# Whole-unit weight transfers, and two more units multiplied in plain float32, in a transformer block of three sublayers

### Which function is being tuned?

```python
x = layernorm(x + attn(x))          # retention: silu(x @ qkv.T), decay-weighted scores, RMS norm, sigmoid gate, @ out_w.T
x = layernorm(x + xattn(x, ctx))    # 32 query heads, 8 kv heads, rotary positions, mask, softmax, @ Wo
x = layernorm(x + ffn(x))           # silu(x @ gate) * (x @ up) @ down, int32 weights times a scale
```

### What was edited?

Every unit is loaded by one transfer with one semaphore per slot. Units 0 and 1 come in four pieces of one 128-row chunk each (256 KB) and units 2 and 3 in two pieces, with a semaphore for each piece. The last output unit of the first attention (`("out", 7)`) and of the cross-attention (`("outx", 7)`) join `WHOLE`: their `w_hi`, `w_lo`, `y_hi` and `y_lo` steps are left out, and they are multiplied in plain float32, with `y` itself or a float32 copy of it (`yx_full`) as the other operand. The counts of the semaphores follow.

```diff
-WHOLE = {UNIT["q", 0], UNIT["k", 0]}
+WHOLE = {UNIT[name] for name in (("q", 0), ("k", 0), ("out", GROUPS - 1), ("outx", GROUPS - 1))}
 SPLIT = [n for n in range(len(UNITS)) if n not in WHOLE]
+COPIED = [n for n in range(len(UNITS)) if n not in WHOLE or n >= FFN_START]
+PIECES = {0: [slice(k, k + 1) for k in range(KC)], 1: [slice(k, k + 1) for k in range(KC)],
+          2: [slice(0, 2), slice(2, 4)], 3: [slice(0, 2), slice(2, 4)]}
...
-    def wait_loaded(eng, n, h):
-        eng.wait_ge(raw_in[n % RING][h], 16 * (n // RING + 1))
+    def wait_loaded(eng, n, k):
+        if n in PIECES:
+            j = [rows.start <= k < rows.stop for rows in PIECES[n]].index(True)
+            eng.wait_ge(piece_in[n][j], 16)
+        else:
+            eng.wait_ge(raw_in[n % RING], 16 * (n // RING + (n % RING not in PIECES)))
...
-                for h, rows in enumerate(halves(n)):
-                    if n >= RING and h == 0:
-                        sp.wait_ge(unit_used, n - RING + 1)
+                if n >= RING:
+                    sp.wait_ge(unit_used, n - RING + 1)
+                for j, rows in enumerate(PIECES.get(n, [slice(0, unit_shape(n)[0])])):
                     dst = slot_rows(raw, n, rows)
...
-                    sp.dma_start(dst, src).then_inc(raw_in[n % RING][h], 16)
+                    sp.dma_start(dst, src).then_inc(piece_in[n][j] if n in PIECES else raw_in[n % RING], 16)
...
             def z_hi(g):
                 wait_out_of_turn(act, ("z", g))
+                if is_whole(("out", g)):
+                    return
...
+                if is_whole(("outx", i)):
+                    nc.scalar.activation(yx_full[i % len(yx_hi)][:, :, :], heads_of(y_ps), ACT.Copy)\
+                        .then_inc(yx_full_done, 1)
+                    return
                 nc.scalar.activation(yx_hi[i % len(yx_hi)][:, :, :], heads_of(y_ps), ACT.Copy).then_inc(y_hi_done, 1)
...
             def z_lo(g):
-                dve.wait_ge(y_hi_done, g + 1)
+                if is_whole(("out", g)):
+                    return
+                dve.wait_ge(y_hi_done, splits_before("out", g) + 1)
...
             def yx_lo_of(i):
-                dve.wait_ge(y_hi_done, GROUPS + i + 1)
+                if is_whole(("outx", i)):
+                    return
...
+                    if n in PIECES and n in WHOLE:
+                        wait_loaded(pe, n, rows.start + m)
                     ins = nc.tensor.matmul(bank, left, right, start=(first and m == 0),
```

More of the change, by code:

```diff
@@ L106, with is_whole, splits_before, wholes_before @@
 FFN_START = UNIT["f_gate", 0]
-WHOLE = {UNIT["q", 0], UNIT["k", 0]}
+WHOLE = {UNIT[name] for name in (("q", 0), ("k", 0), ("out", GROUPS - 1), ("outx", GROUPS - 1))}
 SPLIT = [n for n in range(len(UNITS)) if n not in WHOLE]
+COPIED = [n for n in range(len(UNITS)) if n not in WHOLE or n >= FFN_START]
+PIECES = {0: [slice(k, k + 1) for k in range(KC)], 1: [slice(k, k + 1) for k in range(KC)],
+          2: [slice(0, 2), slice(2, 4)], 3: [slice(0, 2), slice(2, 4)]}
+def is_whole(name):
+    return UNIT[name] in WHOLE
+def splits_before(kind, g):
+    return sum(not is_whole((kind, i)) for i in range(g))
+def wholes_before(kind, g):
+    return g - splits_before(kind, g)
+OUT_SPLITS = splits_before("out", GROUPS)
 LO_STEPS = [UNIT[name] for name in (("v", 1), ("gate", 1), ("v", 6), ("gate", 6), ("kx", 0), ("kx", 0))]
@@ L156, in build @@
     w_hi = sb("w_hi", [P, RING, KC * DIM], FP32R)
+    w_cast = sb("w_cast", [P, RING, KC * DIM], over="w_hi")
     x_raw = sb("x_raw", [P, KC, SEQ])
@@ L211, in build @@
     yx_hi = [sb(f"yx_hi{n}", [P, GROUP, SEQ], FP32R, over="decay_sb", skip=2 * n) for n in range(OUT_LAG - 1)]
+    yx_full = [sb(f"yx_full{n}", [P, GROUP, SEQ], over="decay_sb", skip=2 * n) for n in range(OUT_LAG - 1)]
     yx_lo = [sb(f"yx_lo{n}", [P, GROUP, SEQ], FP32R, over="decay_sb", skip=2 * n + 1) for n in range(OUT_LAG - 1)]
@@ L235, in build @@
     consts_in, table_in, norm_w_in, scales_in = (sem(n) for n in ("consts_in", "table_in", "norm_w_in", "scales_in"))
-    raw_in = [[sem(f"raw_in{s}_{h}") for h in range(2)] for s in range(RING)]
+    raw_in = [sem(f"raw_in{s}") for s in range(RING)]
+    piece_in = {n: [sem(f"piece_in{n}_{j}") for j in range(len(PIECES[n]))] for n in PIECES}
     stored = sem("stored")
@@ L257, in build @@
     y_lo_done = sem("y_lo_done")
+    yx_full_done = sem("yx_full_done")
     onehot_done = sem("onehot_done")
@@ L366, in hi_of @@
             def hi_of(n, h):
-                if n in WHOLE:
+                if n not in COPIED:
                     return
-                wait_loaded(act, n, h)
                 rows = halves(n)[h]
+                wait_loaded(act, n, rows.start)
                 src = slot_rows(raw, n, rows)
                 src = src.bitcast(INT32) if n >= FFN_START else src
-                nc.scalar.activation(slot_rows(w_hi, n, rows), src, ACT.Copy).then_inc(hi_done, 1)
+                dst = slot_rows(w_cast if n in WHOLE else w_hi, n, rows)
+                nc.scalar.activation(dst, src, ACT.Copy).then_inc(hi_done, 1)
             next_half = [0]
@@ L606, in lo_of @@
                     return
-                dve.wait_ge(hi_done, 2 * SPLIT.index(n) + h + 1)
+                dve.wait_ge(hi_done, 2 * COPIED.index(n) + h + 1)
                 rows = halves(n)[h]
@@ L640, in scale_z @@
                 wait_turned(dve, ("z", g))
-                if g >= 1:
-                    dve.wait_ge(y_lo_done, g)
+                if g >= 1 and is_whole(("out", g - 1)):
+                    wait_used(dve, ("out", g - 1))
+                elif g >= 1:
+                    dve.wait_ge(y_lo_done, splits_before("out", g))
                 heads = slice(g * GROUP, (g + 1) * GROUP)
@@ L823, in yx_lo_of @@
             def yx_lo_of(i):
-                dve.wait_ge(y_hi_done, GROUPS + i + 1)
+                if is_whole(("outx", i)):
+                    return
+                dve.wait_ge(y_hi_done, OUT_SPLITS + splits_before("outx", i) + 1)
                 n = i % len(yx_hi)
@@ L904, in wait_unit @@
             def wait_unit(n, h):
-                if n in WHOLE:
-                    wait_loaded(pe, n, h)
+                if n in WHOLE and n >= FFN_START:
+                    pe.wait_ge(hi_done, 2 * COPIED.index(n) + h + 1)
+                elif n in WHOLE:
+                    wait_loaded(pe, n, halves(n)[h].start)
                 else:
@@ L920, in products @@
                     some = slice(0, rows_of(k))
-                    hi, lo, full = (slot_rows(t, n, rows)[some, k - rows.start, :] for t in (w_hi, w_lo, raw))
+                    whole = w_cast if n >= FFN_START else raw
+                    hi, lo, full = (slot_rows(t, n, rows)[some, k - rows.start, :] for t in (w_hi, w_lo, whole))
                     if n in WHOLE:
@@ L956, in output @@
                 n, g = UNIT[name], name[1]
-                pe.wait_ge(y_lo_done, g + 1 + (GROUPS if name[0] == "outx" else 0))
-                hi, lo = (yx_hi, yx_lo) if name[0] == "outx" else (y_hi, y_lo)
-                y_parts = (None, hi[g % len(hi)], lo[g % len(lo)])
+                cross = name[0] == "outx"
+                if not is_whole(name):
+                    pe.wait_ge(y_lo_done, (OUT_SPLITS if cross else 0) + splits_before(name[0], g) + 1)
+                elif cross:
+                    pe.wait_ge(yx_full_done, wholes_before("outx", g) + 1)
+                else:
+                    wait_out_of_turn(pe, ("z", g))
+                hi, lo = (yx_hi, yx_lo) if cross else (y_hi, y_lo)
+                y_parts = (yx_full[g % len(yx_full)] if cross else y, hi[g % len(hi)], lo[g % len(lo)])
                 for h in (0, 1) if half is None else (half,):
@@ L1086, in cross_times_v @@
                     wait_out_of_bank(pe, ("vx", i // GROUP))
-                pe.wait_ge(gated, GROUPS) if i == 0 else pe.wait_ge(y_lo_done, GROUPS + i)
+                if i == 0:
+                    pe.wait_ge(gated, GROUPS)
+                elif is_whole(("outx", i - 1)):
+                    pe.wait_ge(yx_full_done, wholes_before("outx", i))
+                else:
+                    pe.wait_ge(y_lo_done, OUT_SPLITS + splits_before("outx", i))
                 nc.tensor.matmul(y_ps[:, :], vx[:, i, :], p_t[:, :, :], start=True, stop=True).then_inc(y_done, 1)
```

### What does the profiler show before the change?

One profiled execution on the slowest core, in us unless ns is written; L12 is line 12 of the kernel. 1 busy time (PEld: TensorE's weight loads), 2 busy tenths in 40 slices (PEclk: granted clock), 3 DMA queues, 4 the chain that ended last, 5 costly groups with the idle time before them and its releaser, 6 DMA issues.

```text
span 293.9 us, 3601 instructions; the slowest of 8 cores (285.4 to 293.9 us)
## 1 busy us (share of the span) xinstructions
PE 261.2 (89%) x1234; PEld 204.8 (70%) x1234; DVE 239.2 (81%) x308; ACT 210.2 (72%) x352; POOL 0.4 (0%) x5
## 2 busy tenths in 40 slices
PE   5886998995899999999999986989599999999991
PEld 3354777784788888888888864667477676658981
DVE  2038687983978989889997999999999999769944
ACT  6747786865786969879896979276777675849730
POOL 0000000000000000000000000000000000000000
PEclk9799999999599999999999999899779999999998
DMA  6999999999999999999999999265447777374000
GB/s 114 309 261 328 321 292 353 339 275 321 294 287 340 308 321 319 298 357 289 337 362 305 272 336 308 110 224 207 143 144 224 233 259 219 119 228 170 2 0 36
DMA packets 21329, 73.19 MB, mean 249 GB/s; under 512 B 2624, under 2 KB 3008, under 8 KB 21312
## 3 DMA queue, kind: packets, MB, share of 16 engines
q1 hardware_dynamic: 21312, 72.97, 78.7%
HBM read 72.70 MB, written 0.26 MB: 248 GB/s over the span
## 4 chain that ended last, share of the span: by engine, by line
PE 44%; DVE 28%; DMA 14%; SPq 6%; issue 5%; ACT 1%; DVEq 0%
PE proj L930 26%; DMA raw<-weights 14%; DVE w_lo L611 14%; PE acc L930 10%; PE turned_ps L974 4%; SPq L331 4%; DVE sined L767 2%; DVE cosed L764 2%; DVE pb L811 2%; DVE neg_max L813 2%; PE y_ps L1008 2%; PE scores_ps L996 2%; SPq L344 1%; DVE yx_lo L827 1%; DVE rotated L774 1%
## 5 line engine op out<-in xcount | busy, mean ns | idle before, releaser
L611 DVE TENSOR_TENSOR w_lo<-raw,w_hi 128x1024 fp32r<-128x1024 f32 (+2 forms) x134 | 155.4, 1205 | 20.2 <-ACT w_hi L374 20.1
L374 ACT ACTIVATE w_hi<-raw 128x1024 fp32r<-128x1024 f32 (+2 forms) x134 | 134.1, 1040 | 20.0 <-DMA raw<-weights 19.9
L930 PE MATMUL proj<-w_hi,x_hi 128*128 128x512 f32 (+1 forms) x176 | 75.7, 430 | 3.5 <-DVE w_lo L611 3.2
L930 PE MATMUL proj<-w_lo,x_hi 128*128 128x512 f32 (+1 forms) x176 | 69.4, 394 | 0.0
L930 PE MATMUL proj<-w_hi,x_lo 128*128 128x512 f32 (+1 forms) x176 | 54.8, 393 | 0.0
L930 PEld LDWEIGHTS proj<-w_hi,x_hi 128*128 128x128 f32 x176 | 33.9, 193 | 11.9 <-issue 4.9
L930 PEld LDWEIGHTS proj<-w_hi,x_lo 128*128 128x128 f32 x176 | 33.5, 191 | 7.4
L930 PEld LDWEIGHTS proj<-w_lo,x_hi 128*128 128x128 f32 x176 | 33.9, 193 | 6.8 <-issue 1.5
L517 ACT ACTIVATE pb<-pb,neg_max 128x128 f32<-128x128 f32 x32 | 12.5, 391 | 16.2 <-DVE neg_max L813 16.2
L930 PE MATMUL acc<-w_hi,yx_hi 128*128 128x512 f32 x32 | 15.1, 473 | 0.0
L930 PE MATMUL acc<-w_hi,y_hi 128*128 128x512 f32 x32 | 13.1, 409 | 0.0
(11 more groups left out here) (128 smaller groups left out, 348.0 us busy)
## 6 DMA issues: line engine op xcount, KB each, us to landing
raw<-weights SPq DMA_DIRECT2D x120, 512.0 KB, 11.2
raw<-ffn_weights SPq DMA_DIRECT2D x13, 512.0 KB, 4.7
raw<-ffn_weights SPq DMA_DIRECT2D x4, 352.0 KB, 4.0
x_raw<-x_t SPq DMA_DIRECT2D x1, 256.0 KB, 3.5
table<-rope_table SPq DMA_DIRECT2D x1, 256.0 KB, 20.6
ctx_raw<-ctx_t SPq DMA_DIRECT2D x1, 256.0 KB, 14.2
x_res<-x_rows SPq DMA_DIRECT2D x1, 256.0 KB, 10.8
raw<-ffn_weights SPq DMA_DIRECT2D x1, 256.0 KB, 3.9
```

The lines of the kernel that those rows point to most:

```text
L374: nc.scalar.activation(slot_rows(w_hi, n, rows), src, ACT.Copy).then_inc(hi_done, 1)
L611: nc.vector.tensor_tensor(slot_rows(w_lo, n, rows), src, slot_rows(w_hi, n, rows).bitcast(FP32), ALU.subtract).then_inc(lo_done, 1)
L930: ins = nc.tensor.matmul(bank, left, right, start=(first and m == 0), stop=(last and m == len(high + low) - 1))
```

### How long did it take before?

| what | value |
| --- | --- |
| median of 3 runs | 294.44 us (294.24 to 295.83) |
| profiled execution: its time, its span | 295.69 us, 293.9 us |
| spans of the 8 cores | 285.4 to 293.9 us |
| busy PE, DVE, ACT | 261.2 us (89%), 239.2 us (81%), 210.2 us (72%) |
| weight transfers of 512 KB | 120 of `raw<-weights`, 13 of `raw<-ffn_weights` |
| moved | 73.19 MB, mean 249 GB/s |
| waits of ACT `w_hi` for DMA `raw<-weights` | 19.9 us in 22 waits, longest 4.5 us |
| waits of DVE `w_lo` for ACT `w_hi` | 20.1 us in 10 waits, longest 11.7 us |

### What happened to the run time?

Run time went down by 2.5%.

The changed kernel takes 287.16 us (287.09 to 288.46, 4 runs) against 294.57 us: a ratio of 0.9751, 95% interval 0.9712 to 0.9791, so about 7.4 us or 2.5% faster. The forecast was 292.8 us with 289.0 as its lower bound.

A forecast was written before the change was run, and what follows sets the result against it. The weight stream was taken as the bound up to 74 us, then TensorE to about 160 us and VectorE until 248 us. Sum: 294.4 - 2.1 + 1.1 - 0.7 + 0.1 = 292.8 us, range 289.0 to 296.3.

The forecast's parts named there:

- I take 3% more rate: Weight stream up to 74 us: whole-unit transfers reach about 323 GB/s, saving 2.1 us on 70 us of stream.
- the term called weak: The assumed rate gain of the weight stream, 3%, named the least certain term; each per cent is 0.7 us.
- The price beside it: Weight stream, 70 us long: each per cent of rate is worth 0.7 us.
- the later landing of a unit's first half: While the stream leads: the first half's copy (1.06 us) no longer overlaps the second's landing, about 1.1 us later, once.
- The reason given for the rate: Weight transfers: a unit read as one contiguous megabyte, 8 KB per partition, half as many completions; 3% more rate.
- The start, "nothing": First two units: four chunks each start TensorE earlier, but the third unit still waits for its bytes; gain nothing.
- The plain units, 0.6 us net: Last output units of both attentions: summed as -0.7 us for the first and +0.1 for the cross-attention's.
- forecast at nothing net: Cross-attention's plain unit: two subtractions go, TensorE waited only 0.60 us behind them, 0.7 us more TensorE at the end.
- The strongest way to slower: Rate stays, later landing paid twice (2.2 us), 0.7 us of TensorE per plain unit: 298.0 us; slower given 0.20.

### Why the prediction missed the size

The change makes the kernel 2.5% faster, 294.57 to 287.16 us (ratio 0.9712 to 0.9791), where 292.8 us was forecast with 289.0 as the lower bound. The way was right and the size was not.

**The main cause.** From 15 to 45 us the weight stream runs at 332 GB/s instead of 302 (means of the eight cores), so on the slowest core the chain of waits runs along TensorE from 34 to 154 us, where before it stood 21.09 us at one transfer, up to 72 us. Each 512 KB half of before read 4 KB of every 8 KB of memory, and a whole-unit transfer reads the megabyte through. That this pattern is what costs was shown by a kernel that keeps the old two transfers, the 4 KB packets, the completions and the waits and only stores each half as one contiguous block: 284.97 us and 337 GB/s, against 293.41 us and 305 GB/s for the same kernel with the old layout.

**Why 10% of rate is worth about 6 us.** A group of the first attention (its gating, the product of gate and attention result, ends it) takes TensorE 16.87 us for five units, 5 x 1.049 MB, which is 311 GB/s. At 302 the stream falls behind that pace and TensorE waits for it; at 332 it keeps ahead. Three groups and a small product take TensorE 3 x 16.87 + 0.89 = 51.5 us by itself; from the first gating to the fourth the kernel before took 57.5 us and the changed one 52.2 (means of the eight cores), and on the slowest cores 61.1 and 52.4. As the first gating comes later than before, the lead at the fourth is 4.1 us in the mean (84.3 against 88.4 us) and 5.97 on the slowest cores, which set the time. On the slowest core the stall also dropped TensorE's granted clock to the lower of its two levels (1.2 instead of 2.4 GHz) for most of a unit, after the engine had idled 4.0 us: 5.05 us for 12 matmuls that take 2.76. The changed kernel has one such unit too, 3.67 us at 34 us, so this accounts for 1.4 us between the two. With the whole-unit transfers alone, without the two plain units, the kernel took 288.56 us.

**The step that failed: "I take 3% more rate".** It was the term called weak, and it was set at 3% because no row had such a transfer and 334 GB/s was the best stretch. The measured gain where the stream set the time was 10%. The room was read from the wrong place: the forecast started from the 314 GB/s of 52 to 74 us, whereas the stream already held TensorE up from 15 to 45 us, at 302 GB/s, so up to the 334 of a later stretch the room was 10% even with the rates of the trace itself. The price beside it, 0.7 us for each per cent of rate, comes near: ten times that, less the 1.1 us that the forecast took off for the later landing of a unit's first half, is 5.9, and the transfers alone gained 5.8 (294.39 to 288.56 in one comparison). That is in part luck. The price stands for 70 us of stream, while from 45 to 74 us the rate rose only from 318 to 327 GB/s (means of the eight cores), and the sum had no term for the clock that fell with the stall.

**The reason given for the rate was half right.** The forecast spoke of one contiguous megabyte, of 8 KB packets and of half the completions in one breath. Only the first carries the rate from 15 to 45 us. One whole-unit transfer made to land in 4 KB packets still ran at 332 GB/s and took 288.35 us, so packet size is worth some 1.2 us by the medians, which is not clear of noise: the intervals of the two ratios overlap (0.9769 to 0.9834 against 0.9712 to 0.9791). The Trainium skill's page "DMA: Bandwidth & Descriptors", section "Bandwidth", advises batches of at least 1 MiB for 75% of the peak or more; here contiguous transfers of 512 KB ran as fast as those of 1 MB from 15 to 45 us, 337 against 332 GB/s, so the measurement sets that rule aside for this stream. As to the number of transfers, a tiny transfer added behind each unit made the kernel slower (ratio 0.988 against 0.975), but the rate from 15 to 45 us was 333 GB/s in the one of these executions that was traced (289.04 us): a cost there is, only not the one that the change removed. Halving the number of transfers was not needed either, since the kernel with contiguous halves has as many as before.

**The start, "nothing".** Cutting the first two units into four chunks each was forecast to change nothing. The first gating came 1.3 us later in the mean (32.1 against 30.8 us) although the stream was faster after 15 us; with contiguous 512 KB halves it came at 28.0. A chunk reads 2 KB of every 8 KB of memory, and in the first 9 us the changed kernel moved 148 GB/s, against 179 before and 199 with contiguous halves (means of the eight cores). How much of the 1.3 us is the chunks and how much the wait for a whole unit was not tried.

**The plain units, 0.6 us net.** Measured alone they gave 1.0 us (293.41 against 294.39, ratio 0.9942 to 0.9993). In the traces the first one added 0.61 us of lead, near the 0.69 us subtraction that it drops. The second, forecast at nothing net, added 0.65. The forecast counted the 0.60 us that TensorE idled before the last softmax step but one; but with two of its weight subtractions gone VectorE does 2.35 us of them instead of 4.62 there, and the last softmax division comes 7.60 us earlier where the lead had been 6.58. Of these 1.0 us the plain unit itself takes part back (3.43 us of TensorE against 2.86).

**The strongest way to slower** (the rate stays because all eight cores share what sets it, 298.0 us) did not occur, since the rate rose. What the cores share no run tested.

What stays open: why 4 KB of every 8 KB is slow. Reading 8 KB of every 16 KB left the rate at 332 GB/s, so it is not the gap alone (of that run only this rate is used). Nor is the pattern slow throughout: from 45 to 52 us the kernel before ran at 337 GB/s in the mean of its cores, from 15 to 20 us at 239.

### What carries over to other kernels?

Compare the rate of a stream with the pace of the engine that it feeds, in the stretch where it is the bound: here 302 GB/s against a need of 311, and with 332 a stall of some 5 us was gone, with the clock drop behind it on the slowest core. Before cutting a transfer in two for earlier landing, look at what each piece then reads in memory; lay the pieces out as contiguous blocks, which here made even the two-piece form faster than the old layout by 8.4 us.

### What did the runs show of the hardware that was not expected?

From 15 to 45 us, reading 4 KB of every 8 KB ran at 302 to 305 GB/s per core with all eight cores streaming, and the forms with runs of 8 KB or more at 332 to 338 (326 in one run with tiny transfers in between); from 90 to 150 us that difference was gone (328 GB/s for either layout with 4 KB packets). Transfers to 64 of the 128 partitions ran at 234 to 249 GB/s on the slowest core with the DMA engines fully busy, and two of them for each unit made the kernel 345.26 us. 65 transfers of 128 bytes each, one behind each unit from the fifth on, made the kernel a few microseconds slower (ratio 0.988 against 0.975, intervals 0.9822 to 0.9941 and 0.9712 to 0.9791), though they carry next to no bytes.
